# Relu-squared attention with the values as the stationary operand, the aggregate transposed, norms and factors by matmul, and a fifth pipeline stage

**Profiler page.** How to read it: one execution, slowest core, us unless ns; L and a number is a source line. 1 busy time by engine, 2 the same in 40 slices (tenths; PEclk the granted TensorE clock), 3 DMA queues, 4 the chain that set the end, 5 groups by cost and what they waited for, 6 DMA issues and landing times. The chain is left out here.

```text
span 1872.6 us, 27605 instructions
## 1 busy us (share of the span) xinstructions
PE 1286.8 (69%) x8634; PEld 876.9 (47%) x8635; DVE 1229.3 (66%) x2712; ACT 737.6 (39%) x1206; POOL 962.8 (51%) x1086
## 2 busy tenths in 40 slices
PE   3435333378777787778777788338888887856885
PEld 1223122236666566566555568314433333425774
DVE  6788850177787878887787874147776776743232
ACT  1101001245444544444455444016665565632221
POOL 2356566457666666666666654422332332325554
PEclk8555555578888888888888886659999898988777
DMA  4010003400000000000000000030000000001110
GB/s 133 21 27 15 13 13 72 101 9 1 8 8 8 7 6 6 6 6 6 1 6 6 7 4 4 17 93 13 16 13 18 18 18 10 12 18 44 42 41 12
DMA packets 73376, 41.19 MB, mean 22 GB/s; under 512 B 23811, under 2 KB 68716, under 8 KB 73284
## 3 DMA queue, kind: packets, MB, share of 16 engines
q1 hardware_dynamic: 50530, 24.02, 4.9%
q0 software_dynamic: 20384, 11.67, 3.1%
q10 hardware_dynamic: 2370, 4.35, 0.8%
HBM read 31.11 MB, written 23.87 MB: 29 GB/s over the span
## 5 line engine op out<-in xcount | busy, mean ns | idle before, releaser
L1127 PE MATMUL psum<-v,attn 128*128 128x64 f32 x2048 | 287.9, 301 | 25.6 <-ACT aggr L854 17.1
L1127 PEld LDWEIGHTS psum<-v,attn 128*128 128x128 f32 x2048 | 272.0, 214 | 61.1 <-issue 44.2
L1754 DVE TENSOR_REDUCE terms<-psum 128x4 bf16<-128x1024 f32 x128 | 156.9, 1226 | 50.7 <-PE psum L1258 33.1
L637 POOL DMA_INDIRECT yg<-ye_dram,routel x128 | 142.1, 1110 | 61.3 <-issue 36.2
L691 POOL TENSOR_SCALAR veps<-meanvar 128x2 f32<-128x2 f32 x32 | 6.1, 191 | 296.9 <-DVE meanvar L1732 295.8
L929 ACT ACTIVATE prob<-psum 128x512 f32<-128x512 f32 x256 | 138.6, 597 | 40.9 <-PE psum L1222 38.2
L566 POOL DMA_INDIRECT xe_dram<-rows_out,route x128 | 131.9, 1030 | 39.6 <-issue 39.3
L1235 PE MATMUL psum<-prob,v 128*32 128x256 f32 x1024 | 141.6, 399 | 0.7 <-ACT pvT L934 0.4
L839 ACT ACTIVATE attn<-psum 128x1024 f32<-128x1024 f32 x128 | 129.9, 1015 | 10.1 <-PE psum L1110 9.0
L1136 PE MATMUL psum<-ident,o 128*128 128x128 f32 x256 | 48.8, 353 | 117.8 <-DVE silu_g L1688 91.0
L614 POOL TENSOR_TENSOR o_inv<-o_max,minus_half 128x16 f32<-128x16 f32 x32 | 107.6, 3363 | 2.7
(11 more groups left out here) (300 smaller groups left out, 3025.3 us busy)
## 6 DMA issues: line engine op xcount, KB each, us to landing
x4n_dram<-x4n SPq DMA_DIRECT2D x16, 256.0 KB
w<-in_w POOLq DMA_DIRECT2D x48, 64.0 KB, 2.4
x_in<-in_x SPq DMA_DIRECT2D x8, 256.0 KB, 2.9
xe_dram<-zero_rows SPq DMA_DIRECT2D x8, 256.0 KB, 3.4
x_dram<-x1s SPq DMA_DIRECT2D x8, 256.0 KB, 2.4
xe_dram<-rows_out,route POOLq DMA_INDIRECT x128, 2.1
xe<-xe_dram SPq DMA_DIRECT2D x16, 128.0 KB, 2.5
ye_dram<-ye SPq DMA_DIRECT2D x16, 128.0 KB, 2.3
```

The costliest lines, as they stand in the source:

```text
L637: pool.indirect_dma_start(yg[fetch.p][:, j, k, :], None, ye_dram, bass.IndirectOffsetOnAxis(ap=where[:, j, K0 + k:K0 + k + 1], axis=0), bo ...
L1127: mm = pe.matmul(psum[:, 4 + j, (head % HALF) * DV:(head % HALF + 1) * DV], attn[g % RING][:, h, c * SEQ + j * P:c * SEQ + (j + 1) * P], v ...
L1754: dve.tensor_reduce(heads[:, :, jp, :], psum[:, 4:6, :].rearrange("q a (b k) -> q a b k", b=2), AX, ALU.max, negate=True).then_inc(s["max_ ...
```

**Timings so far.**

| | before |
|---|---|
| median of 3 runs | 1877.0 us (1874.96 to 1881.53) |
| the profiled execution, its span | 1874.24 us, 1872.6 us |
| busy in the span: TensorE, VectorE, ScalarE, GpSimd | 69%, 66%, 39%, 51% |
| first and last relu of the stage | 406.4 us, 1173.5 us |
| busy in the 100 us from 600 to 700: TensorE, its weight load, VectorE, ScalarE, GpSimd | 79.87, 61.34, 79.15, 48.43, 66.55 us |
| granted TensorE clock in those 100 us | 0.85 of full |

**Computes.**

```python
queries, gates = (qg[..., :DIM_KEYS], qg[..., DIM_KEYS:])
keys, values = (kv[..., :DIM_KEYS], kv[..., DIM_KEYS:])
queries, keys, values = (l2norm(queries), l2norm(keys), l2norm(values))
sim = jnp.einsum('bhid,bhjd->bhij', queries, keys)
attn = jnp.square(jax.nn.relu(sim))
aggr = jnp.einsum('bhij,bhjd->bhid', attn, values)
out = tanh_norm(aggr) * jnp.tanh(jax.nn.silu(gates))   # tanh_norm(t): tanh(|t|) * t / |t|, per token and head
out = out.transpose(0, 2, 1, 3).reshape(b, n, h * d)
x = x + out @ Wout
```

**Modification.** The values become the stationary operand (128x64) and the squared scores move in 256 columns, so that the aggregate comes out transposed, two heads on the two halves of the partitions; the transposes of the output and their copies are gone. The gates are projected transposed too. The sum of squares by head is a float32 matmul of the squared aggregate, stationary, with a matrix of two columns. The factor of each token and head (16 to a half) is split on GpSimd into three bf16 terms, turned by a bf16 transpose and spread over 128 partitions by a matmul with a 0/1 matrix; VectorE multiplies the gate by it straight from PSUM, and GpSimd multiplies gate by aggregate. The square takes one operand from PSUM; of eight pairs VectorE squares five as before, ScalarE two and GpSimd one instead of three. The scores of a pair now wait for the square, and not only the relu, of two pairs before where VectorE makes it. The pipeline has five stages instead of four, its loop is unrolled by four instead of two, and the pieces are interleaved anew.

```diff
-        POOL_PAIRS = (2, 3, 6)
+        SQUARED_BY = ("dve", "act", "pool", "dve", "dve", "act", "dve", "dve")
...
             def aggregate(q, g):
...
-                for j in range(2):
+                pe.wait_ge(*squared(q, g))
+                for c in range(2):
                     for h in range(2):
                         head = 2 * g + h
-                        for c in range(2):
-                            mm = pe.matmul(psum[:, 4 + j, (head % HALF) * DV:(head % HALF + 1) * DV], attn[g % RING][:, h, c * SEQ + j * P:c * SEQ + (j + 1) * P],
-                                           v[q.p][:, c, head * DV:(head + 1) * DV], start=(c == 0), stop=(c == 1))
+                        mm = pe.matmul(bank[4 + g % 4 // 2][DV * h:DV * h + DV, g % 2 * SEQ:(g % 2 + 1) * SEQ],
+                                       v[q.p][:, c, head * DV:(head + 1) * DV], attn[g % RING][:, h, c * SEQ:(c + 1) * SEQ], start=(c == 0), stop=(c == 1))
                 mm.then_inc(s["attn_read"], 1)
-            def turn_oT(q, hf):
...
-                        mm = pe.transpose(b[:, c * P:(c + 1) * P], o[:, j, c * P:(c + 1) * P], ident[:])
...
+            def sum_squares(q, hf):
...
+                        mm = pe.matmul(b[:, HALF * j + 2 * c:HALF * j + 2 * c + 2], agg_sq[:, c, j * P:(j + 1) * P], pair_sum[:], start=True, stop=True)
...
+            def turn_factor(q, hf):
...
+                    mm = pe.transpose(b16[0:3 * HALF, j * P:(j + 1) * P], factor3[:, j, :, :].rearrange("q m h -> q (m h)"), ident_b[:])
...
+            def spread_factor(q, hf, u):
...
+                    mm = pe.matmul(b[:, c * SEQ:(c + 1) * SEQ], expand[:, 2 * u + c, :], fT[:], start=True, stop=True)
...
             def scores(att, g):
...
+                if SQUARED_BY[g - 2] == "dve":
+                    by = SQUARED_BY.count("dve")
+                    wait(pe, s["attn_made"], by * (att.n - 1) + SQUARED_BY[:g - 1].count("dve") if g >= 2 else by * (att.n - 2) + SQUARED_BY[:g + PAIRS - 1].count("dve"))
...
             def relu(att, g):
...
+                if SQUARED_BY[g] == "act":
+                    act.wait_ge(s["relu_made"], PAIRS * (att.n - 1) + g + 1)
+                    act.activation(r[:], r[:], ACT.Square).then_inc(s["attn_made_act"], 1)
...
             def square(q, g):
-                dve.tensor_tensor(r[:], r[:], r[:], ALU.mult).then_inc(s["attn_made"], 1)
+                dve.tensor_tensor(r[:], psum[:, 2 * (g % 2):2 * (g % 2) + 2, :], r[:], ALU.mult).then_inc(s["attn_made"], 1)
             def norm_of(q, hf):
-                dve.tensor_reduce(o_norm[:], aggr_sq[:].rearrange("q j (h d) -> q (j h) d", d=DV), AX, ALU.add).then_inc(s["o_norm_made"], 1)
+                dve.tensor_scalar(o_norm[:], ring[1][:, 0:2 * HALF].rearrange("q (j h) -> q j h", j=2), 1e-24, None, ALU.max).then_inc(s["o_norm_made"], 1)
-            def gated_output(q, hf):
-                dve.tensor_tensor(o[:], aggr[:], gate[q.p][:, :, 512 * hf:512 * hf + 512], ALU.mult).then_inc(s["o_made"], 1)
+            def gate_unit(q, hf, u):
+                part = gate[q.q][:, 4 * hf + 2 * u:4 * hf + 2 * u + 2, :]
+                dve.tensor_tensor(part, part, ring[F_BANK[hf][u]][:].rearrange("q (c t) -> q c t", c=2), ALU.mult).then_inc(s["gated"], 1)
...
+            def output_of(q, hf):
+                pool.tensor_tensor(oT[:, 4 * hf:4 * hf + 4, :], gate[q.q][:, 4 * hf:4 * hf + 4, :], aggT[hf][q.p][:], ALU.mult).then_inc(s["o_made"], 1)
...
-            pipeline(pe, half)
+            pipeline(pe, half, 5, 4)
```

More of the change, by code:

```diff
@@ L289, in build_program @@
         yg = two("yg", [P, 2, K0, D])
-        x2 = two("x2", [P, 2, D])
-        x2_kept = two("x2_kept", [P, 2, D])
+        x2 = four("x2", [P, 2, D])
+        x2_kept = sb("x2_kept", [P, 2, D])
         stats3 = sb("stats3", [P, 2, 6])
@@ L298, in build_program @@
         qk = sb("qk", [P, 2, 2 * HEADS, DK])
-        squares = two("squares", [P, 512])
+        squares = four("squares", [P, 512])
         norm3 = sb("norm3", [P, 6 * HEADS])
@@ L315, in build_program @@
         v = two("v", [P, 2, HEADS * DV])
-        tanh_g = two("tanh_g", [P, 512])
-        silu_g = two("silu_g", [P, HEADS * DV])
-        gate = two("gate", [P, 2, HEADS * DV])
+        tanh_g = two("tanh_g", [P, 2, SEQ])
+        silu_g = two("silu_g", [P, 4, SEQ])
+        gate = four("gate", [P, PAIRS, SEQ])
         RING = 4
         attn = [sb(f"attn{n}", [P, 2, 512]) for n in range(RING)]
[L321 to L324, removed]
+        aggT = [two(f"aggT{hf}", [P, 4, SEQ]) for hf in range(2)]
+        agg_sq = sb("agg_sq", [P, 4, SEQ])
+        o_norm = sb("o_norm", [P, 2, HALF])
+        o_inv = sb("o_inv", [P, 2, HALF])
+        o_len = sb("o_len", [P, 2, HALF])
+        o_tanh = sb("o_tanh", [P, 2, HALF])
+        o_factor = sb("o_factor", [P, 2, HALF])
+        o_rest = sb("o_rest", [P, 2, HALF])
+        factor3 = sb("factor3", [P, 2, 3, HALF], BF16)
+        fT = sb("fT", [3 * HALF, SEQ], BF16)
+        oT = sb("oT", [P, PAIRS, SEQ])
         x3 = two("x3", [P, 2, D])
@@ L503, in _, with half @@
             sp.sem_inc(s["cleared"], 1)
-            def half(fetch, front, att, tail):
+            def half(fetch, front, att, tail, end):
                 if fetch:
@@ L509, in half @@
                     sp.dma_start(routel[fetch.p][:], rows(route_dram, (fetch.n - 1) * SEQ, SEQ, 2)).then_inc(s["routel_landed"][fetch.p], 16)
[L510 to L514, removed]
+                if end:
+                    sp.wait_ge(s["x3_made"], end.n)
+                    sp.dma_start(rows(x3_dram, (end.n - 1) * SEQ, SEQ, 2), x3[end.p][:]).then_inc(s["x3_stored"][end.p], 16)
+            pipeline(sp, half, 5, 4)
             for p in range(2):
@@ L607, in square, with gather_rows @@
                 pool.tensor_tensor(r[:], r[:], r[:], ALU.mult).then_inc(s["attn_made_pool"], 1)
+            def gather_rows(fetch, j, first):
+                where = routel[fetch.p][:].bitcast(U32)
+                for k in (first, first + 1):
+                    pool.indirect_dma_start(
+                        yg[fetch.p][:, j, k, :], None, ye_dram,
+                        bass.IndirectOffsetOnAxis(ap=where[:, j, K0 + k:K0 + k + 1], axis=0),
+                        bounds_check=last_slot, oob_is_err=False,
+                    ).then_inc(s["yg_landed"][fetch.p], 16)
@@ L629, in half @@
[L629 to L665, removed]
@@ new lines, in split_factor @@
+                n = chain.step(pool.tensor_tensor(o_factor[:], o_tanh[:], o_inv[:], ALU.mult))
+                if hf == 1 or not isinstance(q.n, int) or q.n > 1:
+                    hold(s["fT_ps"], 2 * (q.n - 1) + hf)
+                chain.need(n)
+                n = chain.step(pool.tensor_copy(factor3[:, :, 0, :], o_factor[:]))
+                chain.need(n)
+                n = chain.step(pool.tensor_tensor(o_rest[:], o_factor[:], factor3[:, :, 0, :], ALU.subtract))
+                chain.need(n)
@@ new lines, in split_factor @@
+                n = chain.step(pool.tensor_copy(factor3[:, :, 1, :], o_rest[:]))
+                chain.need(n)
+                pool.tensor_tensor(factor3[:, :, 2, :], o_rest[:], factor3[:, :, 1, :], ALU.subtract).then_inc(s["o_factor_made"], 1)
+            def output_of(q, hf):
+                hold(s["gated"], 4 * (q.n - 1) + 2 * hf + 2)
+                if not isinstance(q.n, int) or q.n > 1:
+                    hold(s["y3_ps"], q.n - 1)
+                pool.tensor_tensor(oT[:, 4 * hf:4 * hf + 4, :], gate[q.q][:, 4 * hf:4 * hf + 4, :], aggT[hf][q.p][:], ALU.mult).then_inc(s["o_made"], 1)
@@ new lines, in half @@
+            def half(fetch, front, att, tail, end):
+                for g in range(PAIRS):
+                    if tail and g == 0:
+                        length_of(tail, 0)
+                    if fetch and g == 0:
+                        if not isinstance(fetch.n, int) or fetch.n > 2:
+                            hold(s["x2_made"], fetch.n - 2)
+                        hold(s["routel_landed"][fetch.p], 16 * fetch.k)
+                    if tail and g == 1:
+                        split_factor(tail, 0)
+                    if end and g == 1:
+                        output_of(end, 1)
+                    if fetch and g < 4:
+                        gather_rows(fetch, g % 2, g // 2 * 2)
+                    if att and SQUARED_BY[g] == "pool":
+                        square(att, g)
+                    if tail and g == 4:
+                        length_of(tail, 1)
+                    if front and g == 4:
+                        hold(s["inv_made"], front.n)
+                        hold(s["v_copied"], 4 * front.n)
+                        vv = v[front.p][:].rearrange("q j (h d) -> q (j h) d", d=DV)
+                        pool.tensor_tensor(vv, vv, inv3[:, 4 * HEADS:].unsqueeze(2).to_broadcast([P, 2 * HEADS, DV]), ALU.mult).then_inc(s["v_made"], 1)
+                    if fetch and g == 5:
+                        hold(s["var3"], fetch.n)
```

(119 more changed lines are left out.)

275 lines of the change are left out of this document (140 added, 135 removed).

**Outcome.** Run time went down by 1.9%.

The kernel after takes 1841.47 us (median of 10, 1830.3 to 1851.13) against 1876.64 us (1872.12 to 1883.79) of the kernel before on the same chip: a ratio of 0.9813, 95% interval 0.9784 to 0.9843, or some 35 us less. About 120 us less had been forecast, and the time lies above the stated range.

What follows compares the result with a forecast made beforehand. A step was taken as the busier engine (TensorE, about 35 us) plus 5 to 6 us of waits, about 40.5 instead of some 49; sixteen steps save about 136 us, less about 16: 1757 us, between 1705 and 1825.

Steps and rivals of the forecast that it cites:

- The wait of 6.5 us at the output transposes: TensorE's wait each step while VectorE's multiply by the gate took 4.64 us beside GpSimd's scaling; claimed to go.
- VectorE falls from 40 to 33 or 34 us a step: VectorE's busy time a step: about 9.7 us of multiplies, sums and copies leave, about 3.2 us come.
- TensorE falls to about 35 us a step: TensorE's work, from 40 us: aggregate 17.6 and transposes 3 leave; aggregate 8.5 to 10, squares 4, factor 2.5 come.
- 5 to 6 us of waits remain: Waits left in each step, because shared banks are refilled in order and scores now also wait for squares.
- Filling and draining give back 16 us: At the pipeline's ends: the longer pipeline returns about 16 us of the about 136 us saved.
- The chain from norm to factor to gate: Rival: waits through four engines and two shared banks make a step 51 us, 1915 us in all; slower 0.13.

**Why the prediction was wrong in size.**

The main cause: TensorE's work of a step, which was to fall from 40 to 35 us, stayed at 40.3, because TensorE has half of its clock in some 18 of the 47 us of a step (an estimate from a mean granted clock of 0.81 with levels of 0.5 and 1; some 15 of 49 before), and what runs there takes nearly twice as long (the same part of the aggregate 1.97 us instead of 1.08). The change is still faster, by 35 us, because TensorE's waits fell from 10.0 to 6.8 us a step: one of 6.5 us is gone, and shorter ones came. That the clock holds back the rest is shown for a part: with nothing changed but the sums of squares widened from 2 to 64 columns by zeros, the clock's mean over 500 us rose from 0.81 to 0.91, TensorE's work of a step fell from 40.3 to 36.1 us, and the kernel took 1798.89 us against 1869.06 before the change, a ratio of 0.9632 instead of 0.9813: 34 us of the missing 85. Some 15 us more came when one piece of VectorE's program was moved as well; some 36 us stay open.

- **The wait of 6.5 us at the output transposes would go: right.** It went with them. TensorE was not busy for 10.0 us of a step before and 6.8 after.
- **VectorE falls from 40 to 33 or 34 us a step: right in kind, larger in size.** It fell from 39.3 to 30.6 us. The estimate left out instructions that the change does not name and that became shorter too: the first one of the inverse root took 1620 ns on average before, and 203 after, and one that normalises rows 1449 and 337. Before the change the former ran beside a square on GpSimd and ended with it (665.70 and 665.64 us in one step).
- **TensorE falls to about 35 us a step: this is the term that failed.** It measured 40.3, more than the 39.4 before. The new pieces were priced from rows at full clock, and at full clock the prices held: eight records of the aggregate 1.08 us (forecast 1.06), the sixteen products of the sums of squares 1.84 us (forecast 1.9). Over all steps aggregate, sums and factor took 17.4 us of a step, by rows, where 15 to 16.5 had been forecast. All the other pieces of TensorE the forecast left at what they took before, and there lies the larger part: 25.4 us instead of 21.2, and 22.4 with the 64 columns. At the lower level the aggregate took 1.97 us, the sums 3.57, and the output projection, which the change does not touch, 6.52 us instead of 3.84. The forecast did not ask at what clock old and new pieces would run in the new order. With the 64 columns, and useless matmuls put into TensorE's wait for the split terms, the clock was 0.94 and the work less the useless part 34.9 us.
- **5 to 6 us of waits remain: too few, though by less.** They are 6.8 us in the kernel after and 7.9 with the 64 columns, where 2.7 us of them are scores that wait for the square of two pairs before. The prediction named such waits and took them for small. At the clock of 0.94 the step was still 44.4 us long, with 7 of them waits. With the combination of the gathered rows moved behind that square on VectorE the kernel took 1811.71 us (0.9658) alone, with as much waiting as before the move (6.7 us a step) but a clock of 0.85, which is not explained, and 1790.86 us (0.9552) with the 64 columns. There the wait went over to the next matmul that needs a shared bank (30.7 us in 500).
- **Filling and draining give back 16 us: near.** The work ahead of the first and behind the last relu grew by 8.1 + 3.2 = 11.3 us.
- **The chain from norm to factor to gate as the way to the slower side: not so.** TensorE waits for the factor 17.8 us in 500, 1.7 us a step.

What VectorE's operand in PSUM is worth: with VectorE's square put back to two SBUF operands, and the scores' wait for it left out, the kernel took 1859.18 us, a ratio of 0.9955. One square of each step then takes 3.89 us beside GpSimd's scaling of the values, as the multiply by the gate did before the change (4.64 us), and TensorE waits 40.8 us in 500 behind it instead of 22.4. But a step in the middle of the stage is no longer for it (47.1 us in both), as the clock is at 0.86 instead of 0.81; most of the loss lies where the pipeline drains. The price of the operand was not measured apart.

The Trainium skill, "SBUF — State Buffer", section "Who interferes with whom", states that a VectorE instruction with two SBUF inputs contends with a GpSimd instruction that reads SBUF, and that one with at most one SBUF input, outside the modes that use both ports, does not. The runs agree for the square: 3.89 us with both operands in SBUF and 1.22 us with one in PSUM, both beside the scaling of 3.6 us.

The Trainium skill, "TensorE: Matmul & The Clock Gate", section "HAM oscillation — how this bites in real kernels", tells of a matmul kernel whose clock falls back in the waits between its bursts. The trace agrees for the second low stretch, which begins behind a wait of 2.87 us. The first one does not follow from waiting alone: the wait ahead of it is the same 1.19 us with 2 and with 64 columns in the sums, and the output projection behind them took 3.84 us, its time at full clock, in two of sixteen steps with 2 columns and in thirteen with 64. Nor are the sums all: what spared those two steps is not known, and in the kernel before, which has no such sums, ten projections took 54.0 us, 5.4 us each.

Open: some 36 us of the forecast (0.9552 against 0.936). With the 64 columns and the moved piece a step is 43.5 us where 40.5 had been forecast: 36.1 us of work instead of 35, and 7.4 us of waits instead of 5 to 6, the longest of them for VectorE's block of inverse root, scaling and combination (2.7 us a step) and for the factor (1.7). An order of VectorE's program that breaks that block up was not tried. Whether the kernel before would gain as much from a fuller clock was not tried either; it had 0.85.

**What to carry to other kernels.**

A TensorE duration read from a row is good for the clock of that row: before adding such durations into a forecast, look at the granted clock where the new work will run, and at what stands ahead of it. Pieces that a change leaves alone can move to another clock too: here they took 4.2 us more of a step. Products that load full weights and move two columns stood ahead of one fall of the clock; widening them by zeros cost 0.05 us for sixteen and brought 1.8%, so it is worth a trial in a like place. When GpSimd is busy in SBUF, one operand from PSUM kept VectorE's square at 1.22 us instead of 3.89. But look for the next wait on the same block before counting a removed one as gain.

**What the runs showed of the hardware that was not expected.**

- Sixteen float32 products with full weights took 1.89 us with 64 columns and 1.84 us with 2, both at full clock. Behind the first the projection ran in 3.84 us in thirteen of sixteen steps; behind the second in two, and else in up to 6.69 us (6.52 us in the step at a granted clock of 0.54).
- 2.5 us of useless matmuls in each step made the kernel faster, 0.9732 against 0.9813, but not once the 64 columns were in (0.966 against 0.9632).
- A float32 aggregate with a 64-wide stationary operand, in pairs on the two halves of the output's partitions, took 1.08 us for four products of 256 columns, where two products of 512 columns with a 128-wide operand (the same columns) took 1.98 us.
- At the turn of the loop, now unrolled by four, TensorE stood 3.4 us for nothing that the profile shows (once in the stage, as the loop turns once); before, with two steps a turn, the like was 0.3 us at the longest. It was not looked into.
